# DLRM tower: first layer's operand packed into four row blocks, per-sample Gram in four column groups spread over three pairs

### Which function is being tuned?

```python
e = jnp.stack([tbl_0[ids[:, 0]], ..., tbl_31[ids[:, 31]]], axis=1)    # [2048, 32, 256] fp32
iu, ju = jnp.triu_indices(32, k=1)
z = jnp.einsum('bnd,bmd->bnm', e, e)[:, iu, ju]                         # [2048, 496]
h = jnp.concatenate([z, dense_ctx], axis=1)                             # [2048, 512]
h = jnp.maximum(h @ W_top1 + b_top1, 0.0)                               # 512 -> 512
h = jnp.maximum(h @ W_top2 + b_top2, 0.0)                               # 512 -> 256
y = h @ W_top3                                                          # 256 -> 1
```

### What was edited?

The Gram is formed one sample per product, 32 columns wide, four products side by side in four column groups (4096 products instead of 2048). A step's eight groups are issued in shares of 3, 3 and 2 behind three successive pairs of transposes instead of all behind one. The first layer's operand holds each dot product once: the products whose higher field is 16 or more go straight to `dots`, the others go to a new buffer `low` and are moved by 15 DMAs a tile into the unused rows of `dots`, and one more DMA brings the dense values. `dots` so has 4 slices instead of 8, and a tile's first layer 4 x 4 products instead of 4 x 8. The bias of the first layer is now added by ScalarE, in four activations instead of one. The layers and the picks stand at other pair indices.

```diff
-NJ = 8
+HALF = NF // 2
+NJ = HALF // 4
...
-COLS = 2
+COLS = 4
 SPC = 4 // COLS
+SPREAD = [3, 3, 2]
...
-PICK_AT = [1, 3, 9, 11]
-LAYER1_AT = [4, 5, 6, 7]
-LAYER2_AT = 10
+PICK_AT = [3, 6, 10, 12]
+LAYER1_AT = [7, 8, 9, 10]
+LAYER2_AT = 11
 LAYER3_AT = 12
...
-    def steps_due(q):
+    def groups_due(q):
         due = []
         for t in range(max(0, PAIR * q // NGT - 1), min(NT, PAIR * q // NGT + 1)):
             for s in range(STEPS):
                 at = last_pair(t, s) + 2
+                shares = SPREAD
                 if t == 0:
                     at = max(at, FIRST_PICK_AT[-1] + 1 + s // 2)
-                if min(at, NQ) == q:
-                    due.append((t, s))
+                    shares = [GROUPS]
+                for k, share in enumerate(shares):
+                    g0 = sum(shares[:k])
+                    if min(at + k, NQ) == q:
+                        due.append((t, s, range(g0, g0 + share)))
         return due
+
+    def steps_done(q):
+        return [(t, s) for t, s, groups in groups_due(q) if GROUPS - 1 in groups]
...
         def dots_of_quadrant(copy, t, s, q):
+            src = gram_of(s % 2)[Q * q:Q * q + Q, :, Q * (q % SPC):Q * (q % SPC) + Q].rearrange("p g j -> p j g")
+            here = slice(SS * s + q, SS * (s + 1), 4)
             for jj in range(P // Q):
-                lo = 1 if jj == 0 else 0
-                c0 = Q * (q % SPC) + NJ * jj
-                src = gram_of(s % 2)[Q * q:Q * q + Q, :, c0 + lo:c0 + NJ]
-                dst = dots[Q * jj:Q * jj + Q, t % 2, lo:NJ, SS * s + q:SS * (s + 1):4]
-                last = copy(dst, src.rearrange("p g j -> p j g"))
-            return last
+                j0 = HALF + NJ * jj
+                copy(dots[Q * jj:Q * jj + Q, t % 2, :, here], src[:, j0:j0 + NJ, :])
+            own = Q * (t % 2)
+            return copy(low[own:own + HALF, :, here], src[0:HALF, 0:HALF, :])
...
+                sp.wait_ge(dots_low, (t + 1) * STEPS)
+                sp.wait_ge(dots_high, (t + 1) * STEPS)
+                own = Q * (t % 2)
+                for c in range(HALF - 1):
+                    jj, j = divmod(c + 1, NJ)
+                    sp.dma_start(dots[Q * jj + HALF + c + 1:Q * jj + Q, t % 2, j, :],
+                                 low[own + c + 1:own + HALF, c, :]).then_inc(packed[t % 2], 16)
+                sp.dma_start(dots[HALF:Q, t % 2, 0, :], dense_t[:, t * P:(t + 1) * P]).then_inc(packed[t % 2], 16)
...
-                for g in range(GROUPS):
+                for g in groups:
                     for h in range(DH):
                         for c in range(COLS):
...
-                    pe.wait_ge(dense_loaded[t % 2], 16 * (t // 2 + 1))
+                    pe.wait_ge(packed[t % 2], 16 * HALF * (t // 2 + 1))
...
-                nc.scalar.activation(h1[:, :], mlp_ps[:, :], ACT.Relu).then_inc(h1_ready, 1)
+                for b in range(KH):
+                    last = nc.scalar.activation(h1[:, b * P:(b + 1) * P], mlp_ps[:, b * P:(b + 1) * P], ACT.Relu,
+                                                bias=b1_sb[:, b:b + 1])
+                last.then_inc(h1_ready, 1)
```

More of the change, by code:

```diff
@@ L54, in dlrm_tower @@
     w2: bass.AP,
+    b1: bass.AP,
     b2: bass.AP,
@@ L68, in dlrm_tower @@
     NQ = NG // PAIR
-    assert DH == 2 and DENSE < Q and KH == 4 and NB2 == 2 and NG % PAIR == 0 and RING % PAIR == 0
+    assert DH == 2 and DENSE == HALF and HALF == 16 and KH == 4 and NB2 == 2 and NG % PAIR == 0 and RING % PAIR == 0
     assert SS == P // FG
@@ L120, in dlrm_tower @@
         dots = sb("dots", [P, 2, NJ, P])
+        low = sb("low", [P, HALF, P])
         parts = sb("parts", [P, PARTS, K, VT, D], BF16)
@@ L128, in dlrm_tower @@
         w2_sb = sb("w2_sb", [P, KH, H2])
+        b1_sb = sb("b1_sb", [P, KH])
         b2_sb = sb("b2_sb", [P, NB2])
@@ L149, in dlrm_tower @@
         consts_loaded = sem("consts_loaded")
-        dense_loaded = [sem(f"dense_loaded{i}") for i in range(2)]
+        packed = [sem(f"packed{i}") for i in range(2)]
         ident_zeroed = sem("ident_zeroed")
@@ L153, in dlrm_tower @@
         row_of_ready = sem("row_of_ready")
-        ones_ready = sem("ones_ready")
         rows_ready = sem("rows_ready")
@@ L225, in _ @@
             sp.dma_start(w2_sb[:, :, :], w2.rearrange("(k p) n -> p k n", p=P)).then_inc(consts_loaded, 16)
+            sp.dma_start(b1_sb[:, :], b1).then_inc(consts_loaded, 16)
             sp.dma_start(b2_sb[:, :], b2).then_inc(consts_loaded, 16)
             sp.dma_start(w3_sb[:, :], w3).then_inc(consts_loaded, 16)
-            sp.wait_ge(ones_ready, 1)
             for t in range(NT):
[L230 to L236, removed]
+                if t + 2 < NT:
+                    sp.wait_ge(hot_made, 1 + max(pick_number[t, f] for f in range(K)))
+                    sp.dma_start(want[:, t % 2, :, :],
+                                 picked_ids[t + 2:t + 3, :].broadcast_to([P, K * P])).then_inc(want_loaded[t % 2], 16)
                 if t >= 2:
@@ L276, in transpose_pair, with multiply_groups @@
                 last.then_inc(transposed, 1)
[L278 to L286, removed]
-                for g in range(GROUPS):
+            def multiply_groups(t, s, groups):
+                if groups[0] == 0:
+                    pairs = last_pair(t, s) + 1
+                    pe.wait_ge(copied_even, (pairs + 1) // 2)
+                    pe.wait_ge(copied_odd, pairs // 2)
+                    if s == 0:
+                        pe.wait_ge(pick_copied, 1 + max(pick_number[t, f] for f in range(K)))
+                    if t * STEPS + s >= 2:
+                        pe.wait_ge(dots_low, t * STEPS + s - 1)
+                        pe.wait_ge(dots_high, t * STEPS + s - 1)
+                for g in groups:
                     for h in range(DH):
@@ L294, in multiply_step @@
                                                     start=(h == 0), stop=(h == DH - 1))
-                last.then_inc(multiplied, 1)
+                if groups[-1] == GROUPS - 1:
+                    last.then_inc(multiplied, 1)
             def pick_rows(t, f):
@@ L317, in layer1 @@
                     pe.wait_ge(dots_high, (t + 1) * STEPS)
-                    pe.wait_ge(dense_loaded[t % 2], 16 * (t // 2 + 1))
+                    pe.wait_ge(packed[t % 2], 16 * HALF * (t // 2 + 1))
                     if t == 0:
-                        pe.wait_ge(consts_loaded, 64)
+                        pe.wait_ge(consts_loaded, 80)
                     else:
@@ L346, in _ @@
                     transpose_pair(q)
-                    for step in steps_due(q):
-                        multiply_step(*step)
+                    for t0, s, groups in groups_due(q):
+                        multiply_groups(t0, s, groups)
                     for u, f in picks_due(t, i):
@@ L356, in _ @@
                         layer3(t - 1)
-            for step in steps_due(NQ):
-                multiply_step(*step)
+            for t0, s, groups in groups_due(NQ):
+                multiply_groups(t0, s, groups)
             for b in range(KH):
@@ L404, in copy_y @@
                 nc.vector.tensor_copy(y[:, t % 2, :], mlp_ps[0:1, 2 * P:3 * P]).then_inc(y_copied, 1)
-            nc.vector.memset(dots[0:Q, :, 0, :], 1.0).then_inc(ones_ready, 1)
             dve.wait_ge(base_loaded, 16)
@@ L418, in _ @@
                 for i, q in enumerate(pairs_of(t)):
-                    for step in steps_due(q - 1):
+                    for step in steps_done(q - 1):
                         copy_dots(*step)
@@ L430, in _ @@
                         copy_y(t - 1)
-            for step in steps_due(NQ - 1) + steps_due(NQ):
+            for step in steps_done(NQ - 1) + steps_done(NQ):
                 copy_dots(*step)
@@ L463, in relu1 @@
                 act.wait_ge(layer1_done, (t + 1) * KH)
-                nc.scalar.activation(h1[:, :], mlp_ps[:, :], ACT.Relu).then_inc(h1_ready, 1)
+                if t == 0:
+                    act.wait_ge(consts_loaded, 80)
+                for b in range(KH):
+                    last = nc.scalar.activation(h1[:, b * P:(b + 1) * P], mlp_ps[:, b * P:(b + 1) * P], ACT.Relu,
+                                                bias=b1_sb[:, b:b + 1])
+                last.then_inc(h1_ready, 1)
             def relu2(t):
@@ L534 @@
     hi = np.maximum(place[iu], place[ju])
-    w1_l[hi // NJ, lo, hi % NJ] = w1[:iu.size]
-    dense = w1.shape[0] - iu.size
-    w1_l[0, :dense, 0] = w1[iu.size:]
-    w1_l[0, dense, 0] = np.asarray(inputs["b_top1"])
+    column = np.where(hi < HALF, lo + 1, hi - HALF)
+    row = np.where(hi < HALF, hi + HALF, lo)
+    w1_l[column // NJ, row, column % NJ] = w1[:iu.size]
+    w1_l[0, HALF:, 0] = w1[iu.size:]
     arrays = {
@@ L548 @@
         "w2": np.asarray(inputs["W_top2"]),
+        "b1": np.ascontiguousarray(np.asarray(inputs["b_top1"]).reshape(-1, P).T),
         "b2": np.ascontiguousarray(np.asarray(inputs["b_top2"]).reshape(-1, P).T),
```

### Where does the old version spend its time?

One profiled execution on the slowest core, in us unless ns is written; L12 is line 12 of the kernel. 1 busy time (PEld: TensorE's weight loads), 2 busy tenths in 40 slices (PEclk: granted clock), 3 DMA queues, 4 the chain that ended last, 5 costly groups with the idle time before them and its releaser, 6 DMA issues.

```text
span 622.6 us, 21716 instructions
## 1 busy us (share of the span) xinstructions
PE 569.4 (91%) x9408; PEld 548.7 (88%) x9408; DVE 314.8 (51%) x835; ACT 279.0 (45%) x865; POOL 447.7 (72%) x455
## 2 busy tenths in 40 slices
PE   1566999999999999999999999999999999999886
PEld 1556998999989899898989989899998989899886
DVE  3765645446554544555454455545445554543641
ACT  2533545444434544444454454445445444444552
POOL 6877777777777777777777777777777777777500
PEclk9988999999999999999999999999999999999999
DMA  6684333334343333434333343433334343333300
GB/s 181 215 303 133 112 103 100 106 101 116 100 115 103 107 113 100 115 101 116 106 110 108 99 117 99 118 104 112 105 103 114 102 114 102 106 110 97 92 2 1
DMA packets 26989, 69.43 MB, mean 112 GB/s; under 512 B 8448, under 2 KB 11408, under 8 KB 26768
## 3 DMA queue, kind: packets, MB, share of 16 engines
q0 software_dynamic: 21504, 58.75, 32.9%
q1 hardware_dynamic: 5248, 9.29, 4.8%
q10 hardware_dynamic: 144, 0.01, 0.0%
HBM read 68.01 MB, written 0.01 MB: 109 GB/s over the span
## 4 chain that ended last, share of the span: by engine, by line
PE 89%; DVE 5%; issue 3%; DMA 1%; ACT 1%; POOL 0%; DVEq 0%; ACTq 0%
PE pick_ps L309 27%; PE gram_ps L293 21%; PE mlp_ps L324 19%; PE tr_ps L274 16%; PE mlp_ps L332 5%; PE mlp_ps L339 2%; DVE rest L396 2%; DVE hot L384 1%; DVE parts L398 1%; DMA emb<-tables,rows 1%; DVE dots L210 1%; DVE xt L194 1%; ACT parts L460 1%; ACT xt L454 0%; DMA ids<-idx 0%
## 5 line engine op out<-in xcount | busy, mean ns | idle before, releaser
L260 POOL DMA_INDIRECT emb<-tables,rows x448 | 446.9, 997 | 139.2 <-issue 134.9
L309 PE MATMUL pick_ps<-hot,parts 128*128 128x128 bf16 x3072 | 186.0, 222 | 16.0 <-ACT xt L454 11.2
L309 PEld LDWEIGHTS pick_ps<-hot,parts 128*128 128x128 bf16 x3072 | 178.1, 99 | 20.6 <-issue 14.1
L194 DVE COPY xt<-tr_ps 128x256 f32<-128x256 f32 x224 | 84.5, 419 | 201.4 <-PE tr_ps L274 200.8
L210 ACT COPY dots<-gram_ps 32x64 f32<-32x64 f32 (+1 forms) x512 | 134.8, 263 | 87.5 <-PE gram_ps L293 53.9
L210 DVE COPY dots<-gram_ps 32x64 f32<-32x64 f32 (+1 forms) x512 | 133.4, 261 | 74.1 <-PE gram_ps L293 50.6
L293 PEld LDWEIGHTS gram_ps<-xt 128*64 128x64 f32 x4096 | 125.0, 138 | 27.8 <-issue 27.8
L293 PE MATMUL gram_ps<-xt 128*64 128x64 f32 x4096 | 133.3, 223 | 16.5 <-issue 16.5
L274 PE MATMUL tr_ps<-ident,emb 128*128 128x128 f32 x896 | 129.1, 277 | 14.3 <-DMA emb<-tables,rows 14.3
L324 PE MATMUL mlp_ps<-dots,w_sb 128*128 128x128 f32 x1024 | 126.0, 277 | 3.1 <-DVE dots L210 3.1
L324 PEld LDWEIGHTS mlp_ps<-dots,w_sb 128*128 128x128 f32 x1024 | 119.1, 192 | 4.5 <-DVE dots L210 3.4
(11 more groups left out here) (16 smaller groups left out, 45.4 us busy)
## 6 DMA issues: line engine op xcount, KB each, us to landing
emb<-tables,rows POOLq DMA_INDIRECT x448, 2.8
stage<-picked SPq DMA_DIRECT2D x8, 512.0 KB, 3.8
want<-picked_ids SPq DMA_DIRECT2D x16, 128.0 KB, 3.2
w_sb<-w SPq DMA_DIRECT2D x1, 2048.0 KB, 10.3
w_sb<-w SPq DMA_DIRECT2D x1, 512.0 KB, 11.1
dots<-dense_t SPq DMA_DIRECT2D x16, 8.0 KB
out<-y SPq DMA_DIRECT2D x16, 0.5 KB
ids<-idx SPq DMA_DIRECT2D x1, 210.0 KB, 4.0
```

The lines of the kernel that those rows point to most:

```text
L194: last = copy(xt[:, :, b0:b0 + ns, f0:f0 + nf], src)
L260: nc.gpsimd.indirect_dma_start(out=emb[:, g % RING, :], out_offset=None, in_=tables, in_offset=bass.IndirectOffsetOnAxis(ap=rows[:, g:g + ...
L309: last = nc.tensor.matmul(pick_ps[:, h, :], parts[:, i, f, v, h * P:(h + 1) * P], hot[:, n % 2, v, :], start=(v == 0 and i == 0), stop=(v ...
```

### What were the times without the change?

| | |
|---|---|
| time before, median of 3 runs | 626.86 us (625.34 to 627.12) |
| the profiled execution: its time, its span | 625.03 us, 622.6 us |
| TensorE matmul (PE) busy | 569.4 us, 91% |
| GpSimd (POOL) busy | 447.7 us, 72% |
| VectorE (DVE), ScalarE (ACT) busy | 314.8 us, 279.0 us |
| chain that ended last, by engine | PE 89%, DVE 5%, issue 3% |
| of it by line: picks L309, Gram L293, first layer L324, transposes L274 | 27%, 21%, 19%, 16% |

### What was predicted before the run?

Gathers were to bind at 35.0 us a tile; the last issues near 587 us, lands about 3 us later, then 6, 7, 3.7 and 6 us end near 613 us, plus 4 makes 617 us, range 603 to 630 us.

### Did it help?

The edit cost 23.4% of the run time.

The changed kernel takes 772.38 us (median of 4 runs, 768.7 to 777.83) where the kernel before takes 626.18 us: a ratio of 1.234 (95% interval 1.226 to 1.242). The profiled execution took 770.57 us, its span is 768.4 us, and TensorE's mean granted clock fell from 0.995 to 0.871.

The account below looks back on a forecast made before the run.

Parts of the forecast that it names:

- most of TensorE's gain becomes waiting for gathers: Each tile: TensorE would need only 29 to 32.5 us, gathers bind at 35.0 us, so TensorE waits for them.
- the moves counted once, in the last tile, at 7 us: Tail after the last gather's landing: 16 DMAs at 0.31 us of issue each plus the last landing, 7 us.
- the 4 us by which the forecast let the time exceed the span: End of run: 4 us added to the forecast end near 613 us, giving 617 us.
- First layer: TensorE, each tile: 32 of 64 first-layer records drop, at 1.79 us per 16, so about 3.6 us leave.
- Gram: TensorE's Gram: twice the records, half the columns, four side by side; 1.2 to 2.0 us a step, saving 0 to 3.3 a tile.
- the feared case: Each small Gram record keeps costing 31.5 ns: Gram 16.2 us, TensorE 40.6 us a tile, time near 695 us; slower overall 0.19.
- Gathers bind: GpSimd, each tile: 28 gathers at 0.95 us plus 0.30 us of pause set the pace at 35.0 us plus delays.
- The strongest way to the other side: Slowdown through the Gram doubling to 16.2 us a tile at 31.5 ns a record, near 695 us; slower overall 0.19.

### Why was the prediction wrong?

**The main cause.** The kernel took 772.4 us instead of 626.2. The change moves 120 rows a tile from one buffer to another with 15 small DMAs, issued one after another by SyncE at 0.75 us each, and the first layer waits for the last. That is 11.2 us of issue and 2.1 us of landing between the last copy of the dot products and the first layer, in every tile. From the Gram's last share to the first layer this chain takes 19.7 us with the copies. TensorE works in program order, and the program gives it 9.0 us of other work in between, four pairs of transposes among it, so it stands idle for 10.7 us a tile, 172.6 us in all. With the 15 moves left out the kernel took 622.4 us, with all of them issued but off the first layer's path 624.2 us, and with 4 larger moves that carry more bytes 624.7 us (one execution), against 772.4 us. With all moves kept and the layers placed three pairs later, beside more of TensorE's other work, it took 695.1 us. So the cost is a wait for serial issue, and neither the bytes, nor the load on the DMA engines, nor the Gram.

**The step that failed** is the sentence that most of TensorE's gain becomes waiting for gathers, with the moves counted once, in the last tile, at 7 us. Two things were off.
- The path: the moves stand between the dot products and the first layer of every tile, not only of the last. The forecast summed TensorE's work (29 to 32.5 us a tile) and the gathers' (35 us), but not the chain from the Gram through copies, issue and landing to the first layer, which TensorE in its fixed order cannot step over.
- The size: 0.31 us of issue was taken from a load from memory issued alone. The moves cost 0.55 to 0.89 us each, so 16 issues and a landing were 13.3 us in the last tile and not 7.

The size decides. In the run with four moves they and the dense load make a chain of 5.2 us (3.0 for the moves' issue, 2.2 from the dense load's issue to its landing), near the forecast's 7. TensorE then still waited in front of the first layer, 37.8 us in all, but the gathers hid it.

A smaller slip: the 4 us by which the forecast let the time exceed the span are the median minus the span of a faster execution; in the profiled execution itself it was 2.4 us (625.03 against 622.6).

**What the wait brought with it.** TensorE's granted clock falls during the idle 10.7 us and is 0.50 (1.2 GHz) over the next 3.7 us; that is about 2 us a tile more. The second layer waits 0.8 us a tile for ScalarE's activations, four instead of one. Against this the first layer saves 3 us a tile. That leaves 10.7 + 2.0 + 0.8 - 3.0 = 10.5 us; the period grew by 8.5 us (36.1 to 44.6), so the rest of TensorE's work gave back some 2 us. That is mostly the Gram's part: over eight tiles of the traces it takes 6.6 us a tile instead of 8.1, and the pauses in front of it 0.1 instead of 1.0, less what returns to transposes cost.

**First layer: right.** A block of eight records takes 0.96 to 1.09 us at full clock, four blocks about 4.2 us a tile, where it was 7.2 us. That saves 3.0 us; 3.6 us was forecast.

**Gram: the size was right, the worth was not.** A step of 32 samples takes 1.5 to 1.6 us, inside the 1.2 to 2.0 forecast, and the feared case, that each small record keeps the 31.5 ns of a large one, did not come (a share of 48 records takes 0.56 us, 12 ns each). But with four column groups in three shares and the old first layer, TensorE was as busy as before (567.6 us against 569.4) and the kernel took 630.6 us, 0.9% more than before. Each return from column groups to full-width products costs 0.15 us, and three shares a step have three. One burst instead of shares was worse still, 666.6 us, as TensorE then stops before and inside bursts (47.9 us in all against 10.3 in shares). What makes the run in shares slower than the kernel before, with no more work on TensorE, stands in GpSimd's trace: its last gather starts 13.9 us later, and only 9.1 us of that come back in a shorter tail. In the middle eleven tiles (gathers 113 to 420) its gathers take 37.1 us a tile instead of 36.1, without a wait for TensorE.

**Gathers bind: right, but there was little to win.** With the moves issued off the path, GpSimd waits 9 us for TensorE in the whole run and TensorE waits for gathers. The forecast's 35.0 us for 28 gathers is the undisturbed pace: it took 0.95 us from one row, where the mean of all 448 is 0.997 us on the page before. Over its last 391 gathers that run needed 36.8 us per 28 (from 80.5 to 593.8 us), and the kernel before 36.3, which is TensorE's old 36.1 us within one per cent. So even without the moves the change buys 0.5% or nothing: the shorter tail (its last gather starts 26.5 us before the end instead of 35.9) is mostly used up by the later last gather.

The traces show what makes a gather longer than 0.95 us. From the 82nd on, every gather of more than 1.02 us starts while VectorE builds a one-hot matrix, of which a tile has four, and ends 0.81 to 0.82 us after that build's end. This holds for 26 of 26 in the kernel before, 42 of 42 with the moves left out, 48 of 48 with the Gram's change alone, and for all 292 in the traces of the eight kernels. From the kernel before:

```profile
310.14 1.21 DVE L384 TENSOR_TENSOR hot<-want,row_of 128x1024 bf16<-128x1024 uint16 x1
...
310.53 1.64 POOL L260 DMA_INDIRECT emb<-tables,rows  x1 [0.30 <-issue]
```

In the middle eleven tiles these delays are 1.1 us a tile in the kernel before, which with 35.0 makes 36.1, and 1.9 and 2.0 us in the other two. The change moved the picks, and with them the builds. No run moves the builds alone, so the link is read from the traces and not tested, and what in a build holds a gather up stays open.

**The strongest way to the other side** was the wrong one: the forecast's case for a slowdown was 695 us from Gram records at an unchanged price. The kernel was slower by a DMA chain that the forecast itself had priced, in the tail only.

### What carries over to other kernels?

When a change puts DMAs between two stages of an engine that runs in order, lay the whole chain (last producer, every issue in turn, last landing) against the work that the engine has between the two stages, for each tile and not only for the last. Price an issue from rows of the same kind of DMA, and count DMAs before bytes: 15 moves of 60 KB cost 11.2 us, 4 moves of 70.5 KB 3.0 us. Work taken from an engine is worth no more than the distance to the next limit, and here GpSimd's gathers already ran at TensorE's pace.

### What was not expected of the hardware?

- A move within the on-chip buffer takes SyncE 0.55 us of issue for one row and 0.89 us for fifteen; the dense load takes 0.58 us right behind fifteen moves and 0.31 to 0.32 us alone. The Trainium skill says under "DMA: Bandwidth & Descriptors", section "Issuing engines are not separate DMA queues", that the time to initiate a DMA is usually small beside the DMA itself; here a move's issue takes 0.75 us on average, and the dense load behind the moves lands 2.1 us after its issue starts (the profile gives no landing time for the moves themselves). So for moves as small as these the measurement decides the other way, all the more as fifteen issues in turn add up to 11.2 us.
- Four transposes take 0.59 us behind a Gram share in column groups and 0.44 us otherwise.
- A burst of 128 Gram records, 32 columns each, can stop in its middle for up to 2.9 us with no releaser in the profile (16 stops of over 0.3 us, 22 us in all), more than shares of 48, 48 and 32 do (8 stops, 10 us). Every one of the 16 ends 1.3 to 1.6 us after a packet of the instruction queue landed.
- A gather that starts while VectorE builds a one-hot matrix can take up to 2.0 us instead of 0.95 and then ends 0.8 us after the build. Not every build does this to one: in a tile of the kernel before two of the four do.
- TensorE's granted clock falls during an idle stretch of 10.7 us, is 0.50 over the 3.7 us behind it, and is back at 1.00 about 8 us after TensorE resumes.
